# Logarithms ahead of the first decays, one transpose moved, and eight unread matmuls in the last stage of a decoder layer

**Profiler page.** How to read it: one execution, slowest core, us unless ns; L and a number is a source line. 1 busy time by engine, 2 the same in 40 slices (tenths; PEclk the granted TensorE clock), 3 DMA queues, 4 the chain that set the end, 5 groups by cost and what they waited for, 6 DMA issues and landing times.

```text
span 443.7 us, 7232 instructions; the slowest of 8 cores (441.2 to 443.7 us)
## 1 busy us (share of the span) xinstructions
PE 399.5 (90%) x2717; PEld 248.0 (56%) x2717; DVE 367.1 (83%) x407; ACT 323.7 (73%) x479; POOL 174.1 (39%) x126
## 2 busy tenths in 40 slices
PE   3989979766399999999999999999999999999885
PEld 2545434525366666566665656668874555555454
DVE  1784999999798899999999999996479988887334
ACT  2558999979987979797979797850345777776533
POOL 0010069585768166666666666680030000000000
PEclk9999989888599999999999999998899999999968
DMA  7576200243050001010101010399228992000000
GB/s 178 129 209 205 89 0 0 57 86 75 5 146 11 1 1 49 1 47 1 49 3 47 1 49 1 104 156 157 40 62 136 132 227 37 1 2 2 0 1 27
DMA packets 23008, 28.03 MB, mean 63 GB/s; under 512 B 7938, under 2 KB 18531, under 8 KB 22564
## 3 DMA queue, kind: packets, MB, share of 16 engines
q1 hardware_dynamic: 21628, 26.57, 26.9%
q0 software_dynamic: 144, 0.82, 1.1%
q10 hardware_dynamic: 1200, 0.14, 0.2%
HBM read 23.41 MB, written 4.12 MB: 62 GB/s over the span
## 4 chain that ended last, share of the span: by engine, by line
PE 50%; DVE 16%; issue 14%; ACT 12%; DMA 4%; POOL 2%; SPq 0%; DVEq 0%; ACTq 0%; POOLq 0%
PE tiled_ps L1484 9%; DVE weighted L1772 8%; PE pv_ps L1623 6%; PE max_ps L1554 5%; PE exp_ps L1589 5%; PE sum_ps L1501 4%; PE in_ps L302 4%; PE out_ps L1522 4%; DVE h L1795 3%; PE v_ps L1535 2%; DMA w_in<-in_WinT 2%; DMA scratch_kd<-kpart 1%; PE h_ps L1515 1%; DMA ident<-in_ident 1%; PE z_ps L346 1%
## 5 line engine op out<-in xcount | busy, mean ns | idle before, releaser
L1772 DVE TENSOR_TENSOR weighted<-tiled_ps,duT 128x1024 f32<-128x1024 f32 x112 | 130.0, 1210 | 7.0 <-PE tiled_ps L1484 6.9
L1484 PEld LDWEIGHTS tiled_ps<-ident,decay 128*128 128x128 f32 x888 | 96.9, 142 | 47.7 <-ACT decay L1313 32.8
L1313 ACT ACTIVATE decay<-S,A 128x896 f32<-128x896 f32 x120 | 114.5, 1036 | 2.1 <-DVE duT L863 2.1
L1484 PE MATMUL tiled_ps<-ident,decay 128*128 128x128 f32 x888 | 110.9, 277 | 0.8 <-DVE duT L863 0.8
L1358 ACT ACTIVATE PT<-exp_ps 128x512 f32<-128x512 f32 (+1 forms) x104 | 56.3, 595 | 25.8 <-PE exp_ps L1589 25.2
L1810 DVE TENSOR_REDUCE half<-max_ps 128x1 f32<-128x802 f32 x64 | 61.2, 989 | 10.4 <-PE max_ps L1554 10.1
L1501 PE MATMUL sum_ps<-weighted,Bm 128*2 128x512 f32 x448 | 58.3, 592 | 4.4 <-DVE weighted L1772 4.4
L1402 POOL TENSOR_TENSOR hC<-h,C_spread 128x512 f32<-128x512 f32 x26 | 30.9, 1189 | 57.6 <-DVE h L1795 57.6
L1795 DVE TENSOR_TENSOR_SCAN h<-dA,dBu 128x514 f32<-128x514 f32 x32 | 44.4, 1390 | 1.0
L1391 POOL TENSOR_TENSOR dBu<-du_own,B_spread 128x1024 f32<-128x1024 f32 x16 | 38.3, 2396 | 1.1 <-DMA B_spread<-scratch_bcd 1.1
L1589 PE MATMUL exp_ps<-Qg,Kg 102*128 102x256 bf16 (+1 forms) x208 | 33.7, 273 | 0.7 <-DVE Qg L1824 0.7
(11 more groups left out here) (205 smaller groups left out, 579.4 us busy)
## 6 DMA issues: line engine op xcount, KB each, us to landing
Kg<-scratch_kd SPq DMA_DIRECT2D x24, 200.1 KB
scratch_kd<-kpart SPq DMA_DIRECT2D x6, 384.0 KB, 4.6
B_spread<-scratch_bcd SPq DMA_DIRECT2D x8, 256.0 KB, 3.9
xT<-in_xT_before SPq DMA_DIRECT2D x4, 451.0 KB, 8.1
C_spread<-scratch_bcd SPq DMA_DIRECT2D x7, 256.0 KB, 3.6
mask_first<-in_mask SPq DMA_DIRECT2D x1, 1601.0 KB, 13.4
ctx<-in_ctxT SPq DMA_DIRECT2D x3, 512.0 KB, 11.4
pos_all<-in_kpos SPq DMA_DIRECT2D x1, 800.5 KB, 7.8
```

The lines of the kernel that those rows point to most:

```text
L1313: act.activation(E[:, q % EB, d, :], S[:, d, p * SW:(p + 1) * SW], ACT.Exp, scale=A[:, d, n:n + 1]).then_inc(s["exp_done"], 1)
L1484: mm = pe.transpose(tiled[p % TB][:, j, d * P:(d + 1) * P], E[:, (SPANS * n + b * SPANS // NB) % EB, d, at:at + P], keep["ident"][:])
L1772: dve.tensor_tensor(W[:, p % WB], tiled[p % TB][:], duT[:, 2 * i:2 * i + 2, :], ALU.mult).then_inc(s["mult_done"], 1)
```

**Starting point.**

| | before |
|---|---|
| median of three runs | 443.98 us |
| profiled execution: own time | 445.45 us |
| profiled execution: span of the slowest core (core 0) | 443.7 us |
| spans of the eight cores | 441.2 to 443.7 us |
| granted TensorE clock, mean of a core | 0.947 to 0.956 |
| busy: PE / DVE / ACT / POOL | 90% / 83% / 73% / 39% |
| chain that ended last: PE / DVE / issue / ACT | 50% / 16% / 14% / 12% |
| preparation's last transpose of `u_before` starts | 121.50 us |
| last values matmuls (L1623) end | 419.56 us |

**Task.**

```python
def layer(x, ctx, ...):                       # x 2048x256, ctx 1601x256
    # 1: selective state space block
    proj, gate = split(x @ W_in.T)            # 512 channels each
    u     = silu(causal_conv4(proj) + conv_b)
    dt, B, C = split(u @ W_x.T)               # 16, 16, 16
    delta = softplus(dt @ W_dt.T + dt_bias)
    h_t   = exp(delta_t * A) * h_(t-1) + delta_t * B_t * u_t     # 16 states a channel
    y     = (h . C + D_skip * u) * silu(gate)
    x = layernorm(x + y @ W_out.T)
    # 2: cross-attention, 16 heads of 16, with a position bias and a mask
    e = exp(scores - max(scores)); attn = e / (1 + sum(e))
    x = layernorm(x + (attn @ V) @ W_o.T)
    # 3: gated unit; the recurrence over its steps is cut to one step here
    c = sigmoid(x@wf.T + bf') * c0 + sigmoid(x@wi.T + bi') * tanh(x@wc.T + bc')
    return layernorm(x + tanh(x @ wo.T + c @ uo.T + bo))
```

**Change tried.** On TensorE the transpose of block 8 and the read of the mask's flag are put ahead of `first_tiles`. On ScalarE the logarithms of piece 4 and of the core's own positions are put ahead of the decays `first_decays(0, (2,))` and those behind it, and `keys_part(7, 1)` one decay earlier. On VectorE the copy of block 8 moves from before `deltas(4)` to behind the sums of piece 4. `hold` adds eight fp32 matmuls of 128x256 whose results nobody reads: one ahead of the last head sum, three ahead of the first and one ahead of the second tile of the last output projection, three behind the bias of the output unit.

```diff
@@ transpose order, TensorE, preparation
             transpose_du((4, 5, 6, 7))
-            first_tiles()
-            transpose_du((8,))
             pe.wait_ge(keep["flag_set"], 1)
             keep["zeros"] = pe.value_load(keep["flag"][0:1, 0:1], min_val=0, max_val=1)
+            transpose_du((8,))
+            first_tiles()
             keys_less(7, 1)
@@ ScalarE, preparation
             keys_part(6, 2)
+            duT_out((5,))
+            logarithm(4)
+            duT_out((6,))
+            logarithm(0)
             first_decays(0, (2,))
-            duT_out((5,))
             first_decays(0, (3,))
-            duT_out((6,))
-            logarithm(4)
             first_decays(1, (0,))
-            logarithm(0)
+            keys_part(7, 1)
             first_decays(1, (1,))
-            keys_part(7, 1)
             first_decays(1, (2, 3))
@@ VectorE, preparation
-            late_duT(dve, (7, 8))
+            late_duT(dve, (7,))
             deltas(4)
-            sums(4, (0, 1, 2, 3))
-            late_duT(dve, (9, 10, 11, 12))
+            sums(4, (0, 1, 2))
+            sums(4, (3,))
+            late_duT(dve, (8, 9, 10, 11, 12))
@@ TensorE, last stage
                     for t in range(LT):
+                        if g == G - 1:
+                            hold(3 if t == 0 else 1)
                         pe.wait_ge(s["on_done"], g + 1 + (t if g == G - 1 else 0))
@@
                     assert k == RING, k
+                    hold(1)
                     head_sum(G - 1)
                     out_proj(G - 1)
+
+                def hold(n):
+
+                    for _ in range(n):
+                        pe.matmul(pB[2][:, 0, :], keep["ident"][:], x1[:, 0, :], start=True, stop=True)
@@ feed_forward
                         pe.matmul(h_ps[t][:, 0:D], onerow[:], keep["bo"][:], start=True, stop=False, skip_group_check=True)
+                    hold(3)
                     for k in range(DK):
```

**Effect.** Change in run time: -1.1%.

| | before | changed |
|---|---|---|
| median time, first comparison | 444.24 us | 439.40 us |
| ratio with 95% interval, first comparison | | 0.9894, 0.9873 to 0.9914 |
| ratio with 95% interval, second comparison | | 0.9852, 0.9806 to 0.9898 |
| profiled execution: own time / span | 445.45 / 443.7 us | 439.25 / 437.3 us |
| L755 of piece 4 to the clearing of `sum_ps`, core 0 | 20.63 us | 18.22 us |

What follows compares the result with a forecast made beforehand. Bound by the chain that ended last: ScalarE's table changes at the end of preparation, then TensorE, ScalarE and VectorE in turn behind the last values. 444.0 - 1.0 - 1.9 + 0.2 = 441.3 us, range 440.0 to 443.0.

Steps and rivals of the forecast that it cites:

- The two loads: End of preparation, ScalarE: with both logarithms together, two of the 1.28 us table loads go.
- the end of the preparation: Stretch where ScalarE sets the pace and TensorE waits 8.44 us for a key part: 1.0 us gained.
- the earlier start: Logarithm 4 starts about 1.3 us earlier; piece 4's sums, later decays and GpSimd's products about 1.0 us earlier.
- the move of this copy: VectorE, end of preparation: the 0.75 us copy of block 8 moves behind the sums, giving a little back.
- The clock in the last stage: Behind the last values: added matmuls fit TensorE's waits of 1.38 and 0.50 us if the clock holds; 1.9 us gained.
- the second projection tile: Last output projection: gains 0.5 us if the clock holds.
- the transposes: Last stage, TensorE: gain about 0.2 us if the clock holds.
- the gates: Last stage, gate matmuls: gain 1.2 us, five records taking about 1.0 us at full clock instead of 2.05.
- The 0.2 us set aside: Last stage: 0.2 us added back for a core whose clock drops despite the added matmuls.
- The strongest way to a slower end: Last stage: clock falls despite added matmuls, about +3.4 - 1.0, or 446.4 us; slower by over 0.2%: chance 0.05.

Runs made afterwards that it cites:

- first comparison: The changed kernel against the kernel before: 439.40 us against 444.24 us, ratio 0.9894.
- second comparison: The changed kernel, measured once more against the same kernel before: 439.25 us against 446.0 us, ratio 0.9852.

**Why the prediction was too careful.**

The direction was right and the size wrong: 2.7 us were forecast and 4.7 us measured. The main cause of the measured outcome is two things that add: two table loads less on ScalarE ahead of the last part of the keys, and a TensorE clock that no longer falls in the last stage. The reordering of the preparation without the unread matmuls took 3.6 us off (ratio 0.9919), the eight unread matmuls in the kernel before, without the reordering, 2.6 us (0.9942).

**The two loads: seen and not counted in full. This is the step that failed.** The prediction said that two loads of 1.28 us go, and that logarithm 4 starts about 1.3 us earlier, and took only 1.0 us from the end of the preparation: it followed piece 4 from the logarithm through the sums to GpSimd, and there only the earlier start counts. It had itself named the wait that mattered, TensorE's 8.44 us until a key part came. That key part and the next stand behind all four loads in ScalarE's order; without two of them the last one came 2.54 us earlier, counted from the same VectorE instruction, the multiply-add of the last piece (14.54 to 12.00 us), 2 x 1.28 = 2.56, and the end of the preparation, the clearing of `sum_ps`, 2.41 us earlier (20.63 to 18.22 us). When the logarithm of the core's own positions was put back late, which brings the two loads back and leaves logarithm 4 early, the last key part came after 14.66 us, the end of preparation after 20.75 us, and the kernel took 442.12 us (ratio 0.9927). So the early start by itself was worth nothing, and the term should have been about 2.4 us. With it the sum would have been 439.9 us, against 439.4 us measured. The reordering alone measured 3.6 us, with an interval of 2.6 to 4.6 us; what makes it more than the trace's 2.4 us stays open.

**Where the early start does count.** From block 10 on, the last transposes need both the last key part and GpSimd's product of piece 4, `deltas(4)` being the VectorE step that the product waits for. Before, block 10 waited for the key part and started at 118.89 us, and the product was ready some 1.7 us earlier by GpSimd's row (113.25 us plus 3.98 us is 117.23 us). Had only the loads gone, block 10 could have started 2.56 us earlier, at 116.3 us, and the product would have become the wait; this is an estimate from these rows. With the copy of block 8 back ahead of `deltas(4)`, and all else as changed, TensorE waited 1.13 us for that product, and 1.26 of the 2.41 us were lost. The prediction took the move of this copy for a small loss of up to 0.75 us; it was needed for the gain.

**What was not separated.** TensorE's granted clock is 0.50 in this stretch too: before for 10.2 us on seven of eight cores, changed for 10.2 us on two and 6.8 us on six. From `deltas(4)` to the clearing of `sum_ps` the changed kernel takes 12.3 and 12.4 us on the two and 11.6 to 12.1 us on the six. Core 0, from which the 2.41 us are read, had 10.2 us in both, so they do not come from the clock; on the other cores a few tenths may. Nor was the new order on TensorE (block 8 ahead of the first tiles) run by itself.

The Trainium skill ("ScalarE: Activation LUTs", section "What ACT_TABLE_LOAD costs") gives about 2.66 us for a switch of set, 1.28 of them the load and 1.38 a drain. By that, as an estimate, two switches less would have been worth 5.3 us; the traces here show the load of 1.28 us starting 0.02 us behind the last activation, and 2.54 us for two, so the measurement decides for 1.27 us each. Its advice on that page ("Rules for kernel authors"), to do all of one set before the next, the measurement bears out.

**The clock in the last stage: right in its mechanism, and nearly in its size.** The forecast was that three, one and three matmuls of 0.43 us fit VectorE's waits if the clock holds, and that this gives 0.5 us at the second projection tile, 0.2 at the transposes and 1.2 at the gates, 1.9 in all. On the slowest core the stretch from the last head sum to the end went from 23.4 to 21.5 us, 1.9 us; up to the first gate 0.67 us of it (7.87 to 7.20), by the gates 1.08 us (6.36 to 5.28), and the last 0.2 us fell behind the gates, where the forecast had nothing: that the total is met to a tenth is luck. In the median of the eight cores it is 2.9 us (24.37 to 21.47), since on five of them the clock had fallen already between the head sum and the first projection tile and was at 0.50 for about 10 us; the forecast read core 0, where it was at 0.50 for 6.8 us. The 0.2 us set aside for a core whose clock drops all the same were not needed: all eight stayed at 1.00 from the last values to the end of the gates.

**The strongest way to a slower end did not come,** the clock falling in spite of the added matmuls. The nearest to it was the changed kernel with only the first five of the eight unread matmuls: there it did fall on six cores, during the transposes and the first gates, and the kernel took 440.81 us against 439.25. With that last wait left empty the clock is not kept on most cores. What share of the 1.6 us is this and what is spread stays open.

**The rest.** The profiled spans differ by 6.4 us, of which 2.65 us on core 0 come from a stretch at a granted clock of 0.81 during the output projection, which the change does not touch. It appeared in the profiles of three of the seven kernels measured, in that of the changed one when it was run again, and in neither profile of the two halves of the change, which still gained 3.6 and 2.6 us. So it does not carry the explanation; how much of it is in the medians is not shown, as one execution of a kernel was traced in each comparison. The Trainium skill ("TensorE: Matmul & The Clock Gate", section "Seeing it yourself") describes such a level, 13/16 of full speed for a whole die under dense matmuls on several of its cores; in the kernel before it stood on all four cores of each die, for 15.1 us on one and some 4.6 us on the other, in line with that, but in the second profile of the changed kernel on only two of a die's four cores, and in its first on none.

**What to carry to other kernels.**

Count a removed instruction on each chain that passes it, not only on the chain that motivated the move: here two table loads were worth 2.4 us because the last part of the keys stood behind them, while the earlier start that was counted gave nothing by itself. Where two chains meet in one wait, a cut on one gives no more than the slack of the other, so both must be shortened together. In a last stage of short steps in turn, unread matmuls in TensorE's waits kept its clock at 1.00 here and did not delay the first gate (7.20 us after the last head sum with all eight, 7.21 us with five where the clock held). Size them at the full-clock price (0.43 us each here), and look at the trace for whether each group ends before the wait does: the last three did not, by 0.4 us at the first transpose, and it cost nothing only because the gates waited for ScalarE's copies, further on.

**What was not expected of the hardware.**

The granted clock fell on six of eight cores of one kernel although the last idle time left on TensorE was only 0.96 us, ahead of the transposes (2.18 us busy in the 3.00 us from 418.00 to 421.00 us on core 0; the fall came at 421.3 us). This was the kernel with five of the eight unread matmuls. And the level of 0.81 for 4 to 15 us in dense fp32 matmuls came in one profiled execution of the changed kernel and not in the other: first output projection to first maxima took 23.0 us on the two cores that had it for 4.7 us, and 22.2 us on the other six.
